# Expert attention on one Trainium2 core: values computed feature-major, one mask per expert for selection and for input

## The diff under test

The value matmuls swap their operands: the weights of one expert (128 features of a head pair) are now stationary and the tokens move, in two halves of 304, so the value comes out feature-major. The selection mask of an expert (`sel`), which before only masked that expert's input, is computed with the values of the same expert and is kept in bf16 for all eight; VectorE copies the value under it, and later masks the high and the low part of the attention output with it in one instruction. GpSimd no longer does masking or gate scaling. The chosen values are transposed to token-major (`valt`) and gate-scaled by VectorE on the way out of PSUM. The values of the next head pair are no longer made in two lumps but expert by expert, between the output experts; three output experts of the third pair (`LATE`) are moved into the last pair, and the weight splits are listed at other places.

```diff
-            def values1(c, eq):
-                w = piece("val", c, eq)
-                for gi, (t0, r) in enumerate(GRP):
-                    p = open_tile("val", c, eq, gi)
+            def values1(c, e):
+                sel = constb("select")[0:64, (e * C1 + c) * 128:(e * C1 + c + 1) * 128]
+                for hf in range(2):
+                    p = open_tile("sel", c, e, hf)
+                    mm(p[:, 0:HT], sel, onehot_t[0:64, hf * HT:(hf + 1) * HT],
+                       start=True, stop=True).then_inc(tiles_filled, 1)
+                w = piece("val", c, e // 4)
+                for hf in range(2):
+                    p = open_tile("val", c, e, hf)
                     for kc in range(KC):
-                        last = three(p[0:r, :], hn2, w, (slice(None), kc, slice(t0, t0 + r)),
-                                     (slice(None), slice(512 * kc, 512 * kc + 512)), kc == 0, kc == KC - 1)
+                        at = 512 * kc + 128 * (e % 4)
+                        last = three(p[:, 0:HT], w, hn2, (slice(None), slice(at, at + 128)),
+                                     (slice(None), kc, slice(hf * HT, (hf + 1) * HT)), kc == 0, kc == KC - 1)
                     last.then_inc(tiles_filled, 1)
...
             for c in range(C1):
-                values1(c, 1)
+                for hf in range(2):
+                    pe.wait_ge(dve_evac, evacuated("val", c, E0 - 1, hf))
+                for i, groups in enumerate((range(4), range(4, 6))):
+                    p = open_tile("valt", c, i)
+                    for x, gi in enumerate(groups):
+                        t0, r = GRP[gi]
+                        last = nc.tensor.transpose(p[0:r, 128 * x:128 * x + 128], vals_t[c % 2][:, t0:t0 + r], ident)
+                    last.then_inc(tiles_filled, 1)
...
-                for e in range(E0 + 3):
-                    if e == 3:
-                        if c + 1 < C1:
-                            values1(c + 1, 0)
...
-                    if e >= 3:
-                        through_expert(c, e - 3)
...
+                if c + 1 < C1:
+                    values1(c + 1, 0)
+                    values1(c + 1, 1)
+                else:
+                    through_expert(*LATE[1])
+                    through_expert(*LATE[2])
+                for e in range(E0):
+                    if (c, e) not in LATE:
+                        through_expert(c, e)
+                    if c + 1 < C1 and e + 2 < E0:
+                        values1(c + 1, e + 2)
```

On VectorE:

```diff
+            def values1(c, e):
+
+                for hf in range(2):
+                    half = slice(hf * HT, (hf + 1) * HT)
...
+                    dve.wait_ge(tiles_filled, filled("val", c, e, hf))
+                    V.copy_predicated(vals_t[c % 2][:, half], chosen[c % 2][e][:, half].bitcast(mybir.dt.uint16),
+                                      bank("val", c, e, hf)[:, 0:HT]).then_inc(dve_evac, 1)
...
+                dve.wait_ge(gout_hi_done, c + 1)
+                V.tensor_tensor(gout_lo, gout, gout_hi, ALU.subtract).then_inc(gout_split, 1)
                 if c + 1 < C1:
-                    values1(c + 1, 0, range(3))
...
+                    values1(c + 1, 1)
                 for e in range(E0):
                     i = E0 * c + e
...
-                    last = V.tensor_tensor(act_hi[:, o:o + T], gout_hi, chosen[i % 3], ALU.mult)
-                    if e % 2:
-                        last = V.tensor_tensor(act_lo[:, o:o + T], gout_lo, chosen[i % 3], ALU.mult)
-                    last.then_inc(masked_dve, 1)
+                    V.tensor_tensor(act_both[:, :, o:o + T], gout_both,
+                                    chosen[c % 2][e].unsqueeze(1).to_broadcast([128, 2, T]),
+                                    ALU.mult).then_inc(masked, 1)
+                    if c + 1 < C1 and e + 2 < E0:
+                        values1(c + 1, e + 2)
                     if 3 <= e < 7 and c + 1 < C1:
                         weights1(c + 1, (e - 3,))
```

On PE, `through_expert(c, e)` waits for `masked` to reach 8c + e + 1. On GpSimd the following goes:

```diff
-                    if e % 2 == 0:
...
-                        G.tensor_tensor(act_lo[:, o:o + T], gout_lo, chosen[i % 3], ALU.mult).then_inc(masked_pool, 1)
```

More of the change, by code:

```diff
@@ L122, in psum_order @@
         add("act", "onehot_t", hf)
-    def values1(c, eq):
-        for gi in range(6):
-            add("dve", "val", c, eq, gi)
-    values1(0, 0)
+    def values1(c, e):
+        for hf in halves:
+            add("act", "sel", c, e, hf)
+        for hf in halves:
+            add("dve" if e else "act", "val", c, e, hf)
+    for e in range(E0):
+        values1(0, e)
     for c in range(C1):
-        values1(c, 1)
+        for i in range(2):
+            add("dve", "valt", c, i)
         for i in range(3):
@@ L135, in psum_order @@
             add("act", "pv1", c, hf)
[L136 to L139, removed]
-                values1(c + 1, 0)
+        if c + 1 < C1:
+            for e in range(E0):
+                values1(c + 1, e)
     norm(2)
@@ L198, in pieces @@
         out.append((("qkgo", c), 3 * KC * 128 + D))
-    out += [(("qk1", 0), 2 * KC * 128), (("val", 0, 0), KC * 4 * 128)]
+    out += [(("qk1", 0), 2 * KC * 128), (("val", 0, 0), KC * 4 * 128), (("val", 0, 1), KC * 4 * 128)]
     for c in range(C1):
-        out.append((("val", c, 1), KC * 4 * 128))
         if c + 1 < C1:
             out += [(("qk1", c + 1), 2 * KC * 128), (("val", c + 1, 0), KC * 4 * 128)]
-        out += [(("oexp", c, eq), 4 * D) for eq in range(2)]
+        out.append((("oexp", c, 0), 4 * D))
+        if c + 1 < C1:
+            out.append((("val", c + 1, 1), KC * 4 * 128))
+        out.append((("oexp", c, 1), 4 * D))
     return out
@@ L213 @@
 SPLITS0 = {0: (), 1: (5,), 2: (), 3: (6,), 4: (7,), 5: (8,), 6: (9, 10), 7: (11,), 8: (12,), 9: (13,)}
-SPLITS1 = {0: {-1: (16, 17, 18), 3: (19,), 6: (20,), 7: (21,)}, 1: {-1: (22, 23), 3: (24,), 6: (25,), 7: (26,)},
-           2: {-1: (27, 28), 3: (29,)}, 3: {}}
+AT_HEADS, AT_SCORES = {0: (17,), 1: (22,), 2: (27,), 3: ()}, {0: 18, 1: 23, 2: 28}
+AT_EXPERT = {0: {2: 19, 4: 20, 6: 21}, 1: {2: 24, 4: 25, 6: 26}, 2: {2: 29}, 3: {}}
+LATE = ((2, 5), (2, 6), (2, 7))
 def build(nc, io):
@@ L233, in build @@
         w_lo = sb("w_lo", [128, SPLIT, PIECE], F32R)
-        act_hi = sb("act_hi", [128, NACT], F32R)
-        act_lo = sb("act_lo", [128, NACT], F32R)
+        act_both = sb("act_both", [128, 2, NACT], F32R)
+        act_hi, act_lo = act_both[:, 0], act_both[:, 1]
         cst = sb("cst", [128, NCST])
@@ L326, in build @@
         prob1t = by_group(cut(1216))
-        vals = [cut(6 * 128, "p (g n) -> p g n", g=6) for _ in range(2)]
-        gout, gout_hi, gout_lo = cut(T), cut(T), cut(T)
+        vals_t = [cut(T) for _ in range(2)]
+        vals = cut(6 * 128, "p (g n) -> p g n", g=6)
+        gout = cut(T)
+        gout_both = cut(2 * T, "p (a n) -> p a n", a=2)
+        gout_hi, gout_lo = gout_both[:, 0], gout_both[:, 1]
         gate, onehot, ohwork = (cut(6 * 64, "p (g n) -> p g n", g=6) for _ in range(3))
@@ L332, in build @@
         onehot_t = cut(T // 2, dt=BF16)
-        chosen = [cut(T) for _ in range(3)]
+        chosen = [[cut(T // 2, dt=BF16) for _ in range(E0)] for _ in range(2)]
+        assert cut.at <= NX - 3 * PIECE
         cut = Cut(region_x)
@@ L416, in build @@
         prob1_done = sem("prob1_done")
-        vals_done = sem("vals_done")
         gout_split = sem("gout_split")
-        masked_dve = sem("masked_dve")
-        masked_pool = sem("masked_pool")
+        masked = sem("masked")
         expert_mms = sem("expert_mms")
@@ L439, in build @@
         la_lo_done = sem("la_lo_done")
-        vals_begun = sem("vals_begun")
         before_set = sem("before_set")
@@ L462, in last_use @@
             last = {"v0": ("v0", i, 5), "qk1": ("k1", i, 1),
-                    "val": ("val", *name[1:], 5)}[kind]
+                    "val": ("val", i, 4 * name[-1] + 3, 1)}[kind]
             return tiles_filled, filled(*last)
@@ L744, in through_expert @@
                 i = E0 * c + e
-                pe.wait_ge(masked_dve, i + 1)
-                pe.wait_ge(masked_pool, i // 2 + 1)
+                pe.wait_ge(masked, i + 1)
                 o = T * (i % 4)
@@ L773, in _ @@
                 last.then_inc(tiles_filled, 1)
-            values1(0, 0)
+            pe.wait_ge(act_evac, evacuated("onehot_t", 1))
+            for e in range(E0):
+                values1(0, e)
+            pe.wait_ge(wo_added, 2)
             for c in range(C1):
-                values1(c, 1)
+                for hf in range(2):
[6 more added lines that the diff above has]
+                    last.then_inc(tiles_filled, 1)
                 pe.wait_ge(prob1_done, 4 * c + 4)
@@ L786, in _ @@
                     scores1(c + 1)
-                pe.wait_ge(vals_done, c + 1)
+                else:
+                    through_expert(*LATE[0])
+                pe.wait_ge(dve_evac, evacuated("valt", c, 1))
                 pe.wait_ge(act_evac, evacuated("pt1", c, 2))
@@ L797, in _ @@
```

(118 more changed lines are left out.)

## What the kernel has to compute

```python
gates = sigmoid((x @ w_gate).reshape(b, n, HEADS, EXPERTS).transpose(0, 2, 1, 3))
sel = argmax(gates, axis=-1)
gm = one_hot(sel, EXPERTS) * gates
values = einsum('bhne,ehdk,bnd->bhnk', gm, value_experts, x)      # (DIM -> 64)
sim = einsum('bhid,bhjd->bhij', q * SCALE, k)                     # causal mask follows
attn = softmax(sim, axis=-1)
out = einsum('bhij,bhjk->bhik', attn, values)
out = einsum('bhne,ehkd,bhnk->bhnd', gm, output_experts, out)     # (64 -> DIM)
return out.sum(axis=1)
```

## The kernel as it stood

| | before |
|---|---|
| median of 3 runs, us | 592.65 (590.98 to 594.14) |
| span of the profiled execution, us | 590.0 |
| busy PE / PEld / DVE / ACT / POOL, us | 492.9 / 416.8 / 305.8 / 194.7 / 225.5 |
| PE busy in 268 to 418 us of the span | 130.57 of 150.00 |
| granted PE clock in 268 to 418 us | 0.93 |
| granted PE clock in the 40 slices, tenths | 9979999999966799989789999978986555857997 |

### Its profile

How to read it: one execution, slowest core, us unless ns; L and a number is a source line. 1 busy time by engine, 2 the same in 40 slices (tenths; PEclk the granted TensorE clock), 3 DMA queues, 4 the chain that set the end, 5 groups by cost and what they waited for, 6 DMA issues and landing times. The chain is left out here.

```text
span 590.0 us, 9816 instructions
## 1 busy us (share of the span) xinstructions
PE 492.9 (84%) x3951; PEld 416.8 (71%) x3955; DVE 305.8 (52%) x628; ACT 194.7 (33%) x399; POOL 225.5 (38%) x212
## 2 busy tenths in 40 slices
PE   4889989877856799889988997959599999638997
PEld 3568877877755677577767765738479998538997
DVE  0274567666645485597369539755312743353111
ACT  1364541444424632530433252133341102312122
POOL 0158987789582222566158426533000000011000
PEclk9979999999966799989789999978986555857997
DMA  9424101010211100311021402000000000000731
GB/s 309 167 72 147 39 2 36 19 34 13 58 59 36 37 1 19 88 56 54 1 72 51 164 5 72 33 0 1 1 1 3 3 2 2 0 0 8 241 110 42
DMA packets 10828, 30.36 MB, mean 51 GB/s; under 512 B 1688, under 2 KB 3992, under 8 KB 10656
## 3 DMA queue, kind: packets, MB, share of 16 engines
q1 hardware_dynamic: 9920, 28.24, 14.9%
q10 hardware_dynamic: 864, 1.50, 0.8%
HBM read 29.11 MB, written 0.62 MB: 50 GB/s over the span
## 5 line engine op out<-in xcount | busy, mean ns | idle before, releaser
L1645 POOL TENSOR_TENSOR w_lo<-raw,w_hi 128x1024 fp32r<-128x1024 f32 (+1 forms) x30 | 72.1, 2415 | 97.8 <-ACT w_hi L1024 97.8
L587 PE MATMUL acc<-act_hi,w_hi 128*128 128x304 f32 x160 | 54.8, 343 | 22.5 <-POOL act_lo L1731 9.7
L1463 DVE COPY_PREDICATED region_x<-region_x,ring 114x128 f32<-114x128 int32 (+1 forms) x168 | 49.2, 300 | 36.4 <-ACT region_x L1126 20.4
L587 PEld LDWEIGHTS acc<-act_hi,w_hi 128*128 128x128 f32 x160 | 32.5, 203 | 31.4 <-issue 28.3
L587 PE MATMUL ring<-hn_hi,w_hi 128*128 128x304 f32 x128 | 41.8, 326 | 15.1 <-DVE region_x L1357 7.4
L587 PE MATMUL ring<-w_hi,hn_hi 128*114 128x512 f32 (+1 forms) x120 | 49.8, 415 | 1.9 <-issue 1.1
L588 PE MATMUL acc<-act_lo,w_hi 128*128 128x304 f32 x160 | 51.1, 319 | 0.0
L589 PE MATMUL acc<-act_hi,w_lo 128*128 128x304 f32 x160 | 51.0, 319 | 0.0
L588 PE MATMUL ring<-w_lo,hn_hi 128*114 128x512 f32 (+1 forms) x120 | 48.8, 407 | 0.0
L589 PE MATMUL ring<-w_hi,hn_lo 128*114 128x512 f32 (+1 forms) x120 | 48.8, 407 | 0.0
L1740 POOL TENSOR_TENSOR region_x<-region_x,cst 114x128 f32<-114x128 f32 (+1 forms) x6 | 2.2, 406 | 106.6 <-DVE region_x L1573 106.6
(11 more groups left out here) (218 smaller groups left out, 1078.2 us busy)
## 6 DMA issues: line engine op xcount, KB each, us to landing
raw<-in_pieces SPq DMA_DIRECT2D x26, 512.0 KB, 3.6
region_x<-in_mlp SPq DMA_DIRECT2D x9, 512.0 KB, 4.8
raw<-in_mlp SPq DMA_DIRECT2D x7, 512.0 KB, 3.6
region_x<-in_patches SPq DMA_DIRECT2D x2, 864.0 KB, 9.6
csb<-in_csb SPq DMA_DIRECT2D x1, 1596.0 KB, 14.3
raw<-in_pieces SPq DMA_DIRECT2D x4, 256.0 KB, 2.6
region_x<-in_wlin ACTq DMA_DIRECT2D x1, 768.0 KB, 4.4
out_t<-region_x SPq DMA_DIRECT2D x4, 152.0 KB, 1.8
```

Source lines behind the costliest of these rows:

```text
L587: mm(out, w[0][cols_w], x[0][cols_x], start=start, stop=False)
L1463: last = V.copy_predicated(out.rearrange("p (h k) -> p h k", h=2), pick8.bitcast(I32).unsqueeze(2).to_broadcast([r, 2, 64]), data.rearrang ...
L1645: G.tensor_tensor(w_lo[:, n % SPLIT, 0:width], raw[:, n % RAW, 0:width], w_hi[:, n % SPLIT, 0:width].bitcast(F32), ALU.subtract).then_inc( ...
```

## On the chip

The kernel now needs 9.7% more time.

The changed kernel takes 651.03 us (median of 4 runs, 647.57 to 652.71) against 593.26 us before (4 runs): a ratio of 1.0975, interval 1.0937 to 1.1014. It is 58 us slower, where 22 us slower was forecast.

The account below looks back on a forecast made before the run. The prediction took the expert stage to be bound by TensorE and the hand-overs to it, not loads. From 592.65 us it took 24 us of gains and added 46 us of waits: 615 us, range 594 to 638.

Parts of the forecast that it names:

- Work: Expert stage, TensorE: value matmuls of 304 columns take 54 us, not 66, 12 us less; added transposes cost about 2 us.
- Old waits removed: Expert stage: TensorE's waits before expert products, mostly for GpSimd's masked low part, go away, perhaps 14 us over the stage.
- The round trip: Expert stage: TensorE and VectorE wait for each other once per expert, 2.3 us each; some 16 new waits cost 37 us.
- Softmax sums: VectorE, expert stage: the sums fall between value and mask for some experts, costing another 9 us.
- The clock: TensorE: the lower clock after idle could add ten or twenty us more, not counted in the 615 us.
- The forecast's way to a faster kernel: Expert stage: hand-overs cost about 1 us each, 16 us against 24 of gains, ending near 585 us; faster had chance 0.16.

## Review

### Why the prediction was right on the mechanism and wrong on the size

The main cause of the measured outcome is the order of work on VectorE: it copied the value of expert e+2 before it masked expert e+1, while TensorE needed that mask straight after making that value. With the mask alone moved ahead of the copy, the same instructions took 559.35 us in place of 651.03, and TensorE's waits for the mask fell from 51.5 to 2.8 us. In the expert stage TensorE's idle time grew by 36.7 us, and the lower clock, which followed from the waits but for a small part, cost an estimated 26.5 us more; shorter work took some 7 to 10 us off.

The loss can be split in the expert stage, which grew by 56.0 us (209.5 to 265.5). TensorE's idle time grew by 36.7 us (24.6 to 61.3). Of its busy time, 78 us lay in spells at the lower clock, against 19 before; matmuls of 304 columns start every 0.25 us there and every 0.14 us otherwise, so by estimate some 45% of that time is the clock's, 35 us against 8.5, a growth of about 26.5 us. What is left, a gain of about 7 us, falls to the work, which has fewer columns.

- **Work: right.** The forecast took 10 us off for value matmuls of 304 in place of 512 columns, with the transposes counted in. The split above leaves about 7 us. The kernel with the mask moved ahead has the same matmuls and few waits, and there the same split gives 10 us (167.8 us busy, 1.5 of it the clock's, against 184.9 and 8.5). The split loses some 3 us, by estimate, at the 20 waits, because the profile counts the whole 0.30 us of the last matmul before a wait as busy, not the 0.14 us between two starts.
- **Old waits removed: right.** The forecast took 14 us off for waits on GpSimd's masked low part and its neighbours. That group of matmuls had waited 13.9 us in the stage before (9.7 of them for the low part), and after the change nothing of it is left.
- **The round trip: right, its number of turns slightly too small.** The forecast was that TensorE stands still once per expert (a turn) while VectorE copies the last half of a value and then masks. It was put at 2.3 us a turn and measured 2.09 us in the plain turns; 19 turns, not 16, paid it in full. Softmax sums lengthened seven turns to between 2.70 and 3.65 us, as forecast, by 7 us in all in place of 9. Not foreseen: in three turns GpSimd's split of a weight piece fell on the mask, which took about 2.9 us in place of 1.42 and made those waits 3.6 us. In all 51.5 us against a forecast of 46. The net change in idle time, 36.7 us, lies near the 32 us that these terms gave.
- **The clock: this is the step that failed.** The prediction said that the lower clock after idle "could add ten or twenty more" and left it out of the sum. It was not an extra but, for the most part, a consequence of the very waits that were in the sum. By the split above it cost about 26.5 us in the stage, more than the forecast's whole loss of 22 us. That the waits caused it was shown by filling most of them with matmuls that nothing reads: the round trip stayed at 2.39 us from matmul to matmul, the time at the lower clock fell from 85 to 24 us, and the kernel took 624.09 us, 27 us less. One of the 16 spells at the lower clock, 6.8 us from 210.93 us of the span on, came before the first wait for a mask and is not due to these waits; that leaves them about 24 of the 26.5 us.

With the clock's 26.5 us in the sum the forecast would have been about 641 us, already above its range of 594 to 638; the rest of the way to 651 us is mainly the longer waits for the mask, 51.5 us in place of 46. The forecast's way to a faster kernel, that each hand-over costs only 1 us, did not happen: no part of the mask could begin until TensorE's last value matmul had been copied.

The Trainium skill, in "TensorE: Matmul & The Clock Gate", section "What's actually happening", says that the throttled state is the default and that activity releases it. The run with filled waits agrees: with most of the waiting kept busy, the mean clock in the stage was 0.95 in place of 0.84. The Trainium skill, in the same page's section "HAM oscillation — how this bites in real kernels", describes a loop in which TensorE waits for a DMA in each pass and starts the next pass at the lower clock. Here the wait was for VectorE, and the trace agrees in part: the stage had 16 spells at the lower clock after the change against 3 before, but not every turn had one.

### What to carry to other kernels

When two in-order engines serve each other within a loop, write the two queues side by side and ask, for each wait, what its releaser has to wait for first. If the answer is the waiting engine's own previous step, nothing overlaps, however light both engines are loaded; listing the one instruction a turn earlier was the whole remedy here. And when a sum adds idle time on TensorE, price the matmuls that run at the lower clock afterwards too: here every microsecond of added idle cost an estimated 0.65 us more (about 24 for 36.7).

### What the runs showed of the hardware

A wait of 2.09 us did not always lower the clock: over three turns, from 322 to 341 us of the span, the granted clock stayed at 1.00 with TensorE busy for 12.74 of 19.00 us:

```profile
322.00:341.00 19.00, 12.74 (x83) 10.82 (x82) 6.96 (x10) 2.70 (x7) 0.00 (x0) 1.00 0.00 1
```

After a wait of 3.63 us it was at the lower level at once. The first wait of 2.09 us in the stage also came before matmuls at the lower clock, so the length of one wait alone does not tell whether the clock falls.

VectorE's mask of 1216 columns took 1.42 us, and 2.96 us when GpSimd was at work on a weight piece as it began. GpSimd's timeline in the changed kernel at that point:

```profile
341.53 2.34 POOL L1665 TENSOR_TENSOR w_lo<-raw,w_hi 128x1024 fp32r<-128x1024 f32 x1 [23.92 <-ACT w_hi L1042]
```

GpSimd's instruction ended at 343.87 and the mask, which began at 342.19, at 345.15: 1.28 us later. With the softmax sums moved ahead of the value copy, one mask met GpSimd's instruction later in its run (VectorE, then GpSimd):

```profile
358.35 2.52 DVE L1511 TENSOR_TENSOR act_both<-region_x 128x1216 fp32r<-128x1216 f32 x1
```

```profile
357.25 2.34 POOL L1665 TENSOR_TENSOR w_lo<-raw,w_hi 128x1024 fp32r<-128x1024 f32 x1 [15.45 <-ACT w_hi L1042]
```

It took 2.52 us, and again it ended 1.28 us after GpSimd (360.87 and 359.59). So the mask seems to have stood almost still until GpSimd was done, whether the overlap was 1.68 or 1.24 us. The Trainium skill, in "SBUF — State Buffer", section "SBUF: two separate sides", describes an exclusive lock between a VectorE instruction with two SBUF inputs and a GpSimd instruction that reads SBUF, which whoever starts first holds for a whole instruction. The traces agree in these cases; no run here isolated it.
